# Two transformer layers on one core: where layer 1's last condition, output projection, routing and shared feed-forward blocks stand

### What does this kernel compute?

```python
x = x + attn0(cond0(x, side, side, ...))          # 16 heads of 16, causal softmax
x = x + linear_fp8(cond0b(x, side, side, ...))
x = x + attn1(cond1(x, side, side, ...))          # the same, other weights
x = x + moe(cond1b(x, side, side, ...))           # 32 experts, top 6, capacity 384
```

```python
scores = softmax(x2d @ wg_router.T)                       # 1024 tokens, 32 experts
topk_w, topk_idx = top_k(scores, 6)                       # weights scaled to sum 1
# each token is copied to its place in each of its six experts' 384 rows
ye = silu(xe @ w_gate) * (xe @ w_up) @ w_down             # per expert
y  = sum over a token's six places of topk_w * ye
sh = silu(x2d @ ws_gate) * (x2d @ ws_up) @ ws_down        # shared part, all tokens
return y + sh
```

### Which lines change?

In `ratio_of` the ratio `(3, 3)` moves from v = 10 and 11 to v = 12 and 13 (batch 3's `u` = 0 and 1). Batch 2's output projection moves from batch 3's `u` = 2 to `u` = 1 and its addition to x from `u` = 3 to `u` = 1; ACT takes the sigmoid of batch 2 at `u` = 2, with two table loads around it, and DVE makes its condition there; its logits go to the end of `u` = 3, its `subtract_max` and `choose` around the last `scale_o`. After the attention `shared_in(0)` comes ahead of batch 3's output projection and `shared_in(1)` ahead of group 3's logits; `shared_in(2)`, `(3)` and `(4)` come ahead of `shared_out(0)`. ACT and DVE follow with their parts. One wait is new on `y_mm` (it must not overwrite the logits in PJ before they are read) and one on `turn_tokens` (o_scaled, since TB's second bank still holds the last totals).

```diff
@@ ratio_of
-            n = (2, 2 * B + 2)[L] + r
+            n = (2, 2 * B + 2)[L] + r - (L and r > 5)
-                     ((2, 2), (2, 3), (3, 0), (3, 1), (3, 2), (3, 3), None, None))[L][r] or (None, None)
+                     ((2, 2), (2, 3), (3, 0), (3, 1), (3, 2), None, (3, 3), None))[L][r] or (None, None)
@@ ACT, attention
+                        if L and b == B - 1 and u == 2:
+                            sigmoid_x(1, B - 2)
+                            eng.preload_act_table_set("natural_log_exp_and_others")
...
                 totals_inverse(L, B - 1, 1)
+                if L:
+                    score_exp(EARLY)
                 o_out(L, B - 1, 1)
@@ ACT, after attention(1)
+            for t in range(EARLY * GT, (EARLY + 1) * GT):
+                row_out(t)
+            sigmoid_x(1, B - 1)
...
+            shared_silu(0)
+            shared_silu(1)
+            score_exp(GROUPS - 1)
+            for t in range((GROUPS - 1) * GT, NT):
+                row_out(t)
+            shared_silu(2)
+            shared_silu(3)
+            base_out(0)
+            shared_silu(4)
+            shared_silu(5)
+            base_out(1)
@@ PE, y_mm, logits, turn_tokens
                 if b == B - 1:
                     eng.wait_ge(sem(f"x_res_{L}"), b)
+                    if L:
+                        eng.wait_ge(sem("logit_made"), EARLY + 1)
...
-                    eng.wait_ge(sem("x_res_1"), B)
+                    eng.wait_ge(sem("x_res_1"), B - 1)
...
+                    eng.wait_ge(sem("o_scaled"), 2 * NC * B)
@@ PE, attention and after it
-                        if b and u == 2:
+                        if b and u == (1 if L and b == B - 1 else 2):
                             y_mm(L, b - 1)
...
+                        if L and b == B - 1 and u == 3:
+                            logits(EARLY)
                 pv(L, B * QUADS - 1)
-                y_mm(L, B - 1)
+                if L == 0:
+                    y_mm(L, B - 1)
...
-            for q in range(EARLY, GROUPS):
-                logits(q)
-                for t in range(q * GT, (q + 1) * GT):
-                    turn_tokens(t)
-                shared_in(q - EARLY)
-                places(q)
+            shared_in(0)
+            y_mm(1, B - 1)
+            turn_tokens(EARLY * GT)
+            turn_tokens(EARLY * GT + 1)
+            places(EARLY)
+            shared_in(1)
+            logits(EARLY + 1)
+            turn_tokens(EARLY * GT + 2)
+            turn_tokens(EARLY * GT + 3)
             shared_in(2)
+            shared_in(3)
+            places(EARLY + 1)
+            shared_in(4)
             shared_out(0)
-            for n in range(FST, 2 * FST):
-                shared_in(n)
+            shared_in(5)
             shared_out(1)
@@ DVE, attention
-                        if u == 3 and b:
+                        if u == 3 and b and not (L and b == B - 1):
                             residual(L, b - 1)
...
+                        if L and b == B - 1 and u == 1:
+                            residual(L, b - 1)
...
+                        if L and b == B - 1 and u == 2:
+                            condition(1, B - 2)
@@ DVE, end of attention(1)
+                    subtract_max(EARLY)
                     scale_o(1, B - 1, 1)
+                    choose(EARLY)
                     residual(1, B - 1)
-                    condition(1, 2)
-                    condition(1, 3)
-                    subtract_max(2)
-                    choose(2)
-                    place_group(2)
-                    subtract_max(3)
-                    choose(3)
+                    place_group(EARLY)
+                    condition(1, B - 1)
                     gate_shared(0)
+                    subtract_max(EARLY + 1)
                     gate_shared(1)
-                    place_group(3)
+                    choose(EARLY + 1)
+                    gate_shared(2)
+                    place_group(EARLY + 1)
```

More of the change, by code:

```diff
@@ L622, in _, with shared_silu @@
             attention(1)
-            for b in range(EARLY, B):
-                sigmoid_x(1, b)
-            for q in range(EARLY, GROUPS):
-                score_exp(q)
-                for t in range(q * GT, (q + 1) * GT):
-                    row_out(t)
-            for n in range(TOK // 512 * FST):
+            for t in range(EARLY * GT, (EARLY + 1) * GT):
+                row_out(t)
+            sigmoid_x(1, B - 1)
+            def shared_silu(n):
                 rows = slice(0, min(P, FS - n % FST * P))
@@ L637, in _, with base_out @@
                 eng.activation(sg[rows, n % 2, :], S[rows, n % 2 * 2, :], ACT.Silu).then_inc(sem("shared_silu"), 1)
-                if n % FST == FST - 1:
-                    for t in range(n // FST * 4, n // FST * 4 + 4):
-                        eng.wait_ge(sem("base_mm"), t + 1)
-                        eng.activation(base[:, t, :], TB[:, t % 2, 0:C], ACT.Copy).then_inc(sem("base_made"), 1)
+            def base_out(h):
+                for t in range(4 * h, 4 * h + 4):
+                    eng.wait_ge(sem("base_mm"), t + 1)
+                    eng.activation(base[:, t, :], TB[:, t % 2, 0:C], ACT.Copy).then_inc(sem("base_made"), 1)
+            shared_silu(0)
[9 more added lines that the diff above has]
+            base_out(1)
             def silu(e, j, first):
@@ L1485, in _ @@
             attention(1)
-            for n in range(2, TOK // 512 * FST):
+            for n in range(FST, TOK // 512 * FST):
                 gate_shared(n)
```

### Where does the old version spend its time?

The page is one execution under the profiler, slowest core; times in us unless marked ns, Lnnn a source line. Parts: engine busy times, 40 slices in busy tenths (PEclk is TensorE's granted clock), DMA queues, the critical chain, the costliest instruction groups (busy, mean ns, idle before and its releaser), DMA issues.

```text
span 617.2 us, 13234 instructions
## 1 busy us (share of the span) xinstructions
PE 484.3 (78%) x4916; PEld 398.8 (65%) x4916; DVE 493.8 (80%) x963; ACT 336.0 (54%) x663; POOL 216.6 (35%) x165
## 2 busy tenths in 40 slices
PE   0158889898836888998779779899999999999930
PEld 0146667676624666767556435789999999999930
DVE  2997999999977799999936560499999999999910
ACT  4244565655646556575343321376767677777720
POOL 3000000000000000000070767128888888888881
PEclk9988999999976999999798789999999999999965
DMA  8999920000000000000020552747978778779323
GB/s 293 283 239 235 243 83 2 2 2 1 3 1 1 1 2 2 3 2 1 2 98 21 173 195 101 246 161 194 245 194 228 192 216 215 216 206 232 35 21 68
DMA packets 56720, 71.89 MB, mean 116 GB/s; under 512 B 11777, under 2 KB 45036, under 8 KB 56544
## 3 DMA queue, kind: packets, MB, share of 16 engines
q1 hardware_dynamic: 40272, 57.35, 32.1%
q0 software_dynamic: 16400, 13.87, 11.3%
HBM read 42.09 MB, written 37.04 MB: 128 GB/s over the span
## 4 chain that ended last, share of the span: by engine, by line
DVE 49%; PE 29%; issue 12%; ACT 4%; DMA 2%; POOL 1%; DVEq 1%; POOLq 0%; SPq 0%; ACTq 0%
DVE negmax L1226 9%; PE S L761 4%; DVE wgu_s L1497 3%; PE S L948 3%; PE S L792 3%; DVE xgT L1516 3%; DVE both L1094 3%; DVE fwd L1082 3%; PE PJ L711 3%; DVE sg L1525 3%; PE S L779 3%; DVE ek L1522 3%; DVE hidden_s L1531 3%; PE PJ L754 3%; DVE wgu_s L1499 2%
## 5 line engine op out<-in xcount | busy, mean ns | idle before, releaser
L1006 PE MATMUL S<-xgT,wgu_s 128*128 128x384 f32 x576 | 107.9, 339 | 8.2 <-DVE sg L1525 7.4
L1006 PEld LDWEIGHTS S<-xgT,wgu_s 128*128 128x128 f32 x576 | 98.8, 188 | 14.6 <-issue 14.6
L374 POOL DMA_INDIRECT xe_rows<-x_tok,slot_i x48 | 47.3, 986 | 157.5 <-issue 142.3
L385 POOL DMA_INDIRECT out<-sig,y_token x48 | 81.1, 1690 | 38.6 <-ACT sig L665 23.7
L385 POOL DMA_INDIRECT odd_out<-sig,y_token x48 | 81.1, 1689 | 14.6 <-issue 14.3
L463 ACT ACTIVATE prob<-S 128x1536 f32<-128x1536 f32 x32 | 46.4, 1451 | 53.8 <-PE S L761 53.2
L1226 DVE TENSOR_REDUCE negmax<-S 128x4 f32<-128x512 f32 x64 | 58.2, 952 | 16.0 <-PE S L761 16.0
L792 PE MATMUL S<-q_sb,k_sb 32*128 32x128 f32 (+1 forms) x512 | 37.5, 364 | 28.6 <-DVE negmax L1226 28.6
L365 POOL PARTITION_ALL_REDUCE amax_x<-amax_x x1 | 0.7, 742 | 151.5 <-DVE amax_x L1216 151.5
L792 PEld LDWEIGHTS S<-q_sb,k_sb 32*128 32x128 f32 x512 | 24.3, 194 | 38.0 <-DVE negmax L1226 36.3
L1021 PE MATMUL PJ<-wd_s,hidden_s 128*128 128x256 f32 x320 | 43.6, 283 | 1.9 <-ACT sig L665 1.9
(11 more groups left out here) (212 smaller groups left out, 1068.7 us busy)
## 6 DMA issues: line engine op xcount, KB each, us to landing
xe_rows<-x8m SPq DMA_DIRECT2D x4, 3468.0 KB, 38.6
ratio<-xe_rows SPq DMA_DIRECT2D x32, 433.5 KB, 3.7
ek<-in_wgu SPq DMA_DIRECT2D x32, 384.0 KB, 4.5
x8m<-in_wd SPq DMA_DIRECT2D x32, 256.0 KB, 5.4
x<-in_x SPq DMA_DIRECT2D x1, 1024.0 KB, 7.0
odd_out<-x8m SPq DMA_DIRECT2D x1, 1024.0 KB, 27.1
out<-side SPq DMA_DIRECT2D x8, 128.0 KB, 5.5
out<-odd_out POOLq DMA_DIRECT2D x1, 1024.0 KB, 7.9
```

The lines of the kernel that those rows point to most:

```text
L374: eng.indirect_dma_start(xe_rows, bass.IndirectOffsetOnAxis(slot_i[:, t, k:k + 1], 0), x_tok[:, t, :], None, bounds_check=ROWS - 1, oob_is ...
L385: eng.indirect_dma_start((out, odd_out)[j % 2], bass.IndirectOffsetOnAxis(y_token[:, j, t:t + 1], 0), ye_sb[:, j % 2, t, :], None, bounds_ ...
L1006: ins = eng.matmul(S[:, m, 0:CAP], fast(wgu_s[:, j % 2, a, k, m * P:(m + 1) * P]), fast(xgT[:, j % 2, b, k, :]), start=n == 0, stop=n == N ...
```

### How fast was the old version?

| | |
|---|---|
| Median of three runs | 617.4 us (616.84 to 619.31) |
| The profiled execution | 619.11 us, its span 617.2 us |
| Mean granted TensorE clock | 0.938 of full |
| PE busy | 484.3 us, 78% |
| DVE busy | 493.8 us, 80% |
| ACT busy | 336.0 us, 54% |
| POOL busy | 216.6 us, 35% |
| Layer 1's attention | 199 to 342 us |
| Routing, shared part and scatter after it | 342 to 395 us |
| Experts | 395 to 603 us |

### Faster or slower?

The kernel now needs 1.1% less time.

The changed kernel took 610.8 us (median of four runs, 610.52 to 613.31), the kernel before 618.36 beside it (616.84 to 619.81): ratio 0.989, 95% interval 0.985 to 0.993. The profiled execution took 610.88 us, its span 609.0, mean granted clock 0.947 (before: 619.11, 617.2 and 0.938). That is 8.2 us less for the profiled pair and 7.6 for the medians.

What follows compares the result with a forecast made beforehand. The first turn was taken to wait for PE's shared part, the scatter 2.2 us behind. Group 1's start -6.0, POOL's wait -2.3 and that slack gave -10.5; +1.5 made -9.0 from 619.11, hence 610 us, range 606.5 to 614.5.

Steps and rivals of the forecast that it cites:

- The ratio leaves batch 2: Attention steps 11 to 12 and 12 to 13 lose the ratio's halves: -3.6 and -2.5 us.
- It comes into batch 3: Attention steps 13 to 14 and 14 to 15 take the ratio: +1.45 and -1.0 us.
- Step 15 to group 1's slots: From step 15's maxima to group 1's slots: no half clock, y_mm gone from there; together -1.3 us.
- Table loads at nothing: Step 14 on ACT: two table loads and a sigmoid, 3.2 us, are covered and cost nothing, up to 1 without cover.
- The half-clock allowance of +1.0: Attention's end: one half-clock stretch of 1 us put back, making group 1's start -6.0 instead of -6.95.
- POOL's second wait: POOL's wait for group 2's slots in the scatter shrinks from 2.57 to 0.30 us: -2.3.
- The gate goes from PE to the scatter: First turn: base complete at 376 to 381 us, 3 to 8 ahead of the rows, so the scatter gates; turn -10.5.
- The experts' cold start at +1.5: First turn to first addition: PE, idle 3 to 8 us, starts at half clock; +1.5 us, bounds 0 and +3.5.
- The ratio does not only change its place: Rival on attention steps: batch 3 loses what batch 2 wins, group 1 starts as now; -3.0, 616 us; chance 0.09.
- The loads do not drain: Rival on ACT's step 14: the table loads drain as the skill's page has it, +2.8, 613 us; chance 0.08.
- The shared part is not the gate: Rival at the first turn: the shared part stays the gate, base at 388, no cold start, 612 us; chance 0.06.
- the slower case: Rival at the experts' start: they start cold and stay so, three at half clock give 625 us; chance 0.05.

Runs made afterwards that it cites:

- second set: Runs on one chip, with the kernel before at 617.80 us: the changed kernel again (611.51 us) and variants with filling matmuls, an earlier group 1 choice, or both.
- ratio_back: The changed kernel with ratio (3, 3) put back in v = 10 and 11, all else as changed; 615.90 us.
- ratio_only: The kernel before with only ratio (3, 3) moved to v = 12 and 13; 613.92 us.
- loads_twice: The changed kernel with a second sigmoid and one more pair of table loads in step 14 on ACT; 615.09 us.
- warm9: The changed kernel with 9 filling matmuls on PE ahead of the first turn; 612.19 us.
- choose_first: The changed kernel with group 1's choice up to the mask ahead of scale_o in step 14, and its counts ahead of step 15's turned scores; 608.60 us.
- shared_last: The changed kernel with all six shared blocks behind group 3's counts, none filling the waits of the routing; 614.28 us.

### Why was the prediction right?

610.0 was forecast and 610.8 measured; in the profiled executions -9.0 and -8.2 on the span. That the two whole times lie so close is partly luck: I took the 9.0 from the profiled execution, which lay 1.7 above its median. Taken from the median they give 608.4, and the medians came out 7.6 apart (6.3 in the second set). By its steps:

- *The ratio leaves batch 2.* 8.1 and 8.55 us forecast, 8.14 and 8.39 measured; ratio_back brings 11.71 and 10.75 back. Shown.
- *It comes into batch 3.* 8.54 and 8.9 forecast, 8.54 and 8.74 measured. The first is the ratio's: 7.09 in ratio_back, 8.55 in ratio_only. The second number came out, but not its reason. I had counted its -1.0 as the ratio's; with the ratio moved alone the step takes 9.42 us and keeps a half-clock stretch (granted clock 0.50 from 322 to 324), and in ratio_back, with all but the ratio moved, it takes 8.52 at full clock. So the rest of the change freed this step, and the ratio costs 0.2 us in it.
- *Step 15 to group 1's slots.* From step 15's maxima to group 1's transfer 13.16 us, against 14.40 before: -1.24, forecast -1.3. ratio_only has 13.32, so most of this needs no routing moved.
- *Table loads at nothing.* They fitted: the exponentials waited 0.25 us for PE behind them. The cover was used up to that, which loads_twice shows. But the row of DVE above shows a price that I had not looked for: 2.01 us in which DVE waited for the totals with the choice queued behind. It cost the slots nothing there by itself, since PE's counts stand behind the turned scores, which end at 329.77, 1.6 after the mask (328.20); once both were moved it was worth 1.97. The Trainium skill (ScalarE: Activation LUTs, What ACT_TABLE_LOAD costs) prices a switch at the load and a drain of some 1.38 us. No load in these rows has a drain behind it: the next instruction starts 1.30 us after the load did (321.38 to 322.68, 324.23 to 325.53).
- *The half-clock allowance of +1.0.* Mis-sized by 1.0: measured 0. No stretch of the attention's end was below full clock in the changed kernel, and the steps alone gave -7.18 (54.15 to 46.97) where I had said -6.95 without and -6.0 with the allowance. (My bound of -7.6 for no half clock at all does not follow from my terms, which give -6.95 for it.)
- *POOL's second wait.* 2.57 to 0.30 forecast and measured. In ratio_only it was 0.57 without any routing moved, but only because the projection ran at full clock there; had it taken 3.63 again, some 2.2 would have been left (an estimate, 0.57 and the 1.6 of the projection). With the routing moved, group 2's slots were made at 342.32, 6 us before POOL came to them at 348.30. So the forecast reason holds, and with room to spare.
- *The gate goes from PE to the scatter.* Rows at 384.04 (forecast 384.4), `base` at 375.5, just before the forecast 376 to 381; warm9 and choose_first show the turn following the transfer, shared_last that `base` takes over when it comes 13.1 later. That this loses most of what the shared part gains was forecast and is shown: shared_last could give back 8.4 us of it for nothing. What the change is worth beyond the ratio is less sure: 3.4 us at the turn and 0.9 at the first addition by positions (117.29 against 118.19), 2.0 to 3.2 by medians.
- *The experts' cold start at +1.5.* The mechanism was right, the size off by 1.0: +2.49 and +2.57 in two executions of the changed kernel, 1.6 to 3.3 in other kernels, and the more the longer the half clock lasted from the turn on (+1.8 for 5.4 us in choose_first, +2.5 for 7 here, +3.3 for 8.3 in ratio_back). Five executions in which PE waited less than 0.7 us ahead of the turn all had 16.62 to 16.65. I had allowed 5 to 6 us of half clock from the turn on; it was 7, through all of the turns and most of `gate_up(0)`, both wholly on the path.

The two mis-sized terms, -1.0 and +1.0, nearly cancel (-8.8 measured at the first addition, -9.0 forecast). Nothing ties the one to the other, so that the sum is closer than its parts is luck. None of the rivals held. The ratio does not only change its place (ratio_back, ratio_only). The loads do not drain. The shared part is not the gate, and shared_last shows what it looks like when it is. The experts do start cold, but in every profiled execution in which they did the clock came back 5.4 to 8.3 us after the turn, within the first expert; the slower case asked for three experts. (It priced an expert at half clock at 5.3 us more; 5.8 us of PE doubled in an expert of 6.0 are 5.6.)

### What carries over to other kernels?

When the last gate of a stage is a transfer, work pulled ahead of it buys nothing more, and an idle TensorE in front of it costs at the next start; look at the granted clock behind each wait, and give PE work, real or filling, right up to the arrival. A stall that PE suffers can have a second price in the half clock behind it: in loads_twice a delay of 2.5 us on ScalarE became one of 4.05. Whether that second price is paid can differ between executions, so a gain read from one pair of profiles wants the medians beside it (7.9 and 4.3 us for the ratio's move). And where an engine waits, read what is queued behind the waiting instruction: the choice behind DVE's 2.01 us was free to go first.

### What did the runs show of the hardware?

- The half clock begins some time after the pause, not with it, and not always equally late. In the changed kernel PE's last work ended at 375.1 and the clock was 0.81 in the stretch 376.06 to 378.06, half from then on; in choose_first it ended at 375.6 and the clock was full until 380.25, 0.65 in the two us behind it and half at the turn. In warm9 it fell only when PE was at work again. The Trainium skill says that the gate follows recent activity (TensorE: Matmul & The Clock Gate, What's actually happening), which agrees with that delay.
- The same wait is not always followed by the half clock. Ahead of batch 3's projection PE waited 2.77, 2.77 and 2.78 us in the kernel before, shared_last and ratio_only, and the projection took 3.63, 3.49 and 1.99 us.
- In loads_twice 3.83 us of waiting cost 1.6 us more through the clock; in the kernel before a wait of 4.02 us was followed by half clock too.
- The first expert's way from the turn to the addition was 16.62 to 16.65 us at full clock and 18.23 to 19.92 otherwise; the executions also differ by up to 6 us ahead of the mark, which I have not followed up.
